# Causal attention in a fused model: operand rows reordered into 24-row loads, and the second piece of columns split first and loaded from two queues

### What is the reference?

```python
x = x + performer_layer(layernorm(x))
x = x + expert_mixture(layernorm(x))
x = x + attn_plain(layernorm(x))       # L0_attn_b
x = x + expert_mixture(layernorm(x))
x = x + attn_channel(layernorm(x))     # L1_attn_a
x = x + local_layers(layernorm(x))
x = x + attn_position(layernorm(x))    # L1_attn_b
x = x + local_layers(layernorm(x))

# in each of the three:
scores = einsum('bhid,bhjd->bhij', q, k)        # scaled; the plain one adds a bias
scores = where(j <= i, scores, -inf)
y = einsum('bhij,bhjd->bhid', softmax(scores), v)
y = y.transpose(0, 2, 1, 3).reshape(B, T, D) @ Wo
```

### What does the change do?

The DRAM scratch is laid out with the channel of a head outside the head (`s_q`: part, channel, head, token; `s_k`: channel, part, head, token), and the stores write it so. The 72 rows are ordered anew, row = 24 a + 3 d + b for part a of q, part b of k and channel d, in q and k alike. A load then fills 24 rows: three loads for q (every third row) and three for k (24 adjacent rows) in place of nine each of 8 rows. For the first quad the second piece's k is loaded by ScalarE's queue, its q by SyncE's; before, SyncE's had both. ScalarE rounds the second piece's part 1 around its issue of the first piece's k loads, ahead of the stores of v; VectorE forms the second piece's last parts ahead of all events, where before it did so after the sixth. The thresholds of the load semaphores follow the smaller number of loads.

```diff
-        loads = 18 + (24 if near else 0)
+        loads = 6 + (24 if near else 0)
...
-                return 16 * (18 if q < 2 else 18 + loads)
-
-            def load_parts(eng, q, dst, src, of, cols, sem):
-
+                return 16 * (6 if q < 2 else 6 + loads)
+
+            def load_q(eng, q, cols, sem):
+                for b in range(3):
+                    eng.dma_start(qs[b:M_ROW:3, q % 2, :, cols],
+                                  io["s_q"][:, :, 4 * q:4 * q + 4, cols].rearrange("a d h t -> (a d) h t")).then_inc(sem, 16)
+
+            def load_k(eng, q, cols, sem):
                 for a in range(3):
-                    for b in range(3):
-                        r = (3 * a + b) * DH
-                        heads = src[of(a, b), q * 32:q * 32 + 32, cols].rearrange("(h d) t -> d h t", h=4)
-                        eng.dma_start(dst[r:r + DH, q % 2, :, cols], heads).then_inc(sem, 16)
-
-            def load_q(eng, q, cols, sem):
-                load_parts(eng, q, qs, io["s_q"], lambda a, b: a, cols, sem)
-
-            def load_k(eng, q, cols, sem):
-                load_parts(eng, q, ks, io["s_k"], lambda a, b: b, cols, sem)
+                    eng.dma_start(ks[3 * DH * a:3 * DH * (a + 1), q % 2, :, cols],
+                                  io["s_k"][:, :, 4 * q:4 * q + 4, cols].rearrange("d b h t -> (d b) h t")).then_inc(sem, 16)
...
-                            sp.dma_start((io["s_q"], io["s_k"])[x][part, :, pieces[p]],
+                            to = io["s_k"][:, part] if x else io["s_q"][part]
+                            sp.dma_start(to[:, :, pieces[p]].rearrange("d h t -> h d t"),
                                          parts[:, x, part, pieces[p]]).then_inc(stored, 16)
...
                 load_q(sp, 0, pieces[1], loaded_even)
-                load_k(sp, 0, pieces[1], loaded_even)
...
-                        pe.wait_ge(first_loaded, 16 * 18)
+                        pe.wait_ge(first_loaded, 16 * 6)
...
                 round_off(1, 1)
+                round_rest(1, 0)
                 act.wait_ge(stored, 6 * 16)
                 load_k(act, 0, pieces[0], first_loaded)
+                round_rest(1, 1)
                 act.wait_ge(v_ones, 1)
                 for g in range(NG):
                     store_v(g)
-                round_rest(1, 0)
-                round_rest(1, 1)
+                act.wait_ge(stored, 12 * 16)
+                load_k(act, 0, pieces[1], loaded_even)
...
                 leave(1, 1)
+                last_part(1, 0)
+                last_part(1, 1)
                 dve.memset(mx[:], -3e38).then_inc(mx_cleared, 1)
...
                 for u in range(EVENTS_FIRST):
-                    if u == 6:
-                        last_part(1, 0)
-                        last_part(1, 1)
                     event(u)
...
-    io["s_q"] = nc.dram_tensor("s_q", (3, P, T), BF16, kind="Internal").ap()
-    io["s_k"] = nc.dram_tensor("s_k", (3, P, T), BF16, kind="Internal").ap()
+    io["s_q"] = nc.dram_tensor("s_q", (3, DH, H, T), BF16, kind="Internal").ap()
+    io["s_k"] = nc.dram_tensor("s_k", (DH, 3, H, T), BF16, kind="Internal").ap()
```

### Where does the old version spend its time?

One profiled execution on the slowest core, in us unless ns is written; L12 is line 12 of the kernel. 1 busy time (PEld: TensorE's weight loads), 2 busy tenths in 40 slices (PEclk: granted clock), 3 DMA queues, 4 the chain that ended last, 5 costly groups with the idle time before them and its releaser, 6 DMA issues. The chain is left out here.

```text
span 6048.9 us, 182928 instructions
## 1 busy us (share of the span) xinstructions
PE 5472.2 (90%) x75696; PEld 3129.3 (52%) x75696; DVE 4317.5 (71%) x6171; ACT 3658.5 (60%) x6894; POOL 2387.9 (39%) x1785
## 2 busy tenths in 40 slices
PE   8777999767998999999999995999799999999998
PEld 5423444322333666666666662333366666666665
DVE  4345666246774988888888884777488888888886
ACT  1222555333665777777777772566577777777776
POOL 3100000000000766666766760000376666666664
PEclk8888999887999999999999997899899999999999
DMA  0022110011101333333333222110133333233332
GB/s 13 11 50 27 27 27 2 8 32 26 17 17 42 78 85 81 82 81 81 83 79 92 71 71 56 20 30 1 61 84 82 86 75 93 72 88 76 85 76 57
DMA packets 221138, 336.64 MB, mean 56 GB/s; under 512 B 49330, under 2 KB 97266, under 8 KB 219282
## 3 DMA queue, kind: packets, MB, share of 16 engines
q1 hardware_dynamic: 207724, 296.40, 21.1%
q10 hardware_dynamic: 12600, 28.68, 1.9%
HBM read 80.96 MB, written 10.56 MB: 15 GB/s over the span
## 5 line engine op out<-in xcount | busy, mean ns | idle before, releaser
L953 ACT ACTIVATE s_p<-ca_s 128x512 f32<-128x512 f32 (+3 forms) x1920 | 912.6, 534 | 875.7 <-PE ca_s L829 525.8
L1769 POOL TENSOR_TENSOR ll_tm<-ll_raw,ll_tab 128x512 f32<-128x512 f32 x768 | 1114.3, 1461 | 595.0 <-ACT ll_raw L1449 593.1
L992 DVE TENSOR_REDUCE ca_mx<-ca_a 128x1 f32<-128x1024 f32 (+2 forms) x960 | 988.9, 1061 | 464.3 <-PE ca_a L829 330.3
L1757 POOL TENSOR_TENSOR ll_rp<-ll_rp,ll_tm 128x512 f32<-128x512 f32 x768 | 1043.6, 1359 | 432.9 <-DVE ll_rp L1617 402.8
L1216 PE MATMUL ll_proj<-l_qkv,ll_xs 128*128 128x512 f32 x2304 | 1174.9, 608 | 20.7 <-DMA ll_xs<-l_xa 19.0
L1617 DVE TENSOR_TENSOR ll_rp<-ll_raw,ll_tab 128x512 f32<-128x512 f32 x768 | 819.1, 1067 | 0.0
L854 PE MATMUL ca_a<-ca_k,ca_q 72*128 72x512 bf16 (+3 forms) x1920 | 579.2, 373 | 141.3 <-DMA ca_k<-s_k 116.1
L1648 DVE TENSOR_TENSOR ll_rp<-ll_rp,ll_rn 128x512 f32<-128x512 f32 x768 | 598.0, 819 | 63.2 <-ACT ll_rn L1518 61.7
L884 PE MATMUL ca_s<-ca_q,ca_k 75*128 75x512 bf16 (+3 forms) x1920 | 588.4, 363 | 13.5 <-ACT s_p L953 11.2
L871 PE MATMUL ca_o<-s_p,s_v 128*32 128x512 f32 (+3 forms) x3840 | 473.6, 566 | 65.5 <-DVE s_ot L1014 60.2
L1627 DVE TENSOR_REDUCE ll_ss<-ll_sq 128x8 f32<-128x512 f32 x768 | 519.2, 676 | 11.0 <-ACT ll_sq L1440 10.8
(11 more groups left out here) (237 smaller groups left out, 8544.2 us busy)
## 6 DMA issues: line engine op xcount, KB each, us to landing
ll_vw<-ll_vn SPq DMA_DIRECT2D x1152, 132.0 KB
ll_vw<-ll_vn SPq DMA_DIRECT2D x768, 66.0 KB
l_qkv<-l_qkv ACTq DMA_DIRECT2D x30, 512.0 KB
ll_xs<-l_xa SPq DMA_DIRECT2D x384, 32.0 KB, 1.9
lf_xs<-l_xb SPq DMA_DIRECT2D x96, 128.0 KB
ca_q<-s_q SPq DMA_DIRECT2D x81, 128.0 KB
ca_k<-s_k SPq DMA_DIRECT2D x81, 128.0 KB
l_wo<-l_wo ACTq DMA_DIRECT2D x10, 512.0 KB
```

The lines of the kernel that those rows point to most:

```text
L953: act.activation(pt[:, s % 3, h, off:GW], s_ps[:, k % 3, off:GW], ACT.Exp).then_inc(b_exp, 1)
L992: dve.tensor_reduce(mx[:, h:h + heads, i, s], scores[:, :, 0:width], AX.X, ALU.max).then_inc(event_done, 1)
L1757: pool.tensor_tensor(rp[:, par, i, :], rp[:, par, i, :], tm[:, i % 2, :], ALU.add).then_inc(rotated, 1)
L1769: pool.tensor_tensor(t, r, w.to_broadcast([P, 8, 2, LD // 2]), ALU.mult).then_inc(scaled_sin, 1)
```

### How fast was the old version?

| | before |
|---|---|
| median of 3 runs | 6043.76 us (6034.4 to 6055.34) |
| the profiled execution | 6050.99 us, span 6048.9 us |
| granted TensorE clock, mean | 0.945 of full speed |
| TensorE matmul busy | 5472.2 us (90%) |
| VectorE busy | 4317.5 us (71%) |
| ScalarE busy | 3658.5 us (60%) |
| GpSimd busy | 2387.9 us (39%) |
| DMA, mean over the span | 56 GB/s |

### What did the forecast say?

It took the chain store, load, first matmul at each attention stage's start as the bound: 64% of 126.3 us of waits is 81 us, less 6 for contention, about 75 us less: 5969 us, between 5940 and 6008.

### Did it help?

Change in run time: -1.2%.

The changed kernel took 5974.43 us (median of four, 5969.91 to 5984.79) beside 6049.55 us for the kernel before on the same chip: a ratio of 0.988, 95% interval 0.9853 to 0.9907, or about 75 us less. The profiled execution took 5978.91 us, its span is 5976.8 us (72.1 us less), and the mean granted clock is 0.951 (0.945 before).

The account below looks back on a forecast made before the run.

Parts of the forecast that it names:

- the six waits for the operand loads: Start of the three attention stages, two waits each: TensorE idle 126.3 us, nearly all of it on the path to the end.
- The earlier issue: Plain stage: with second rounding and last subtractions put ahead, the second piece's last store lands near 437, 14 us earlier.
- The transfer: Plain stage, second piece's loads: two queues each keeping their rate cut 29.0 us to about 14.5, landing near 451.5.
- its way to a slower end: Loads of 24 rows run at a third of the small ones' rate; second piece 20 us later, about 6100 us; slower 0.03.
- 64% of all waits: Plain stage's gain, some 29 us of 45.4 us, applied as the same share to all 126.3 us: 81 us.
- 6 us for contention: Contention of the loads with the earlier stores may take back 6 us of the 81 us gain.
- the forecast left about 4: Plain stage: TensorE runs out of the first group near 447.4, so about 4 us of the wait stay.

### Why was the prediction right in the time and wrong in one mechanism?

The main cause of the 75 us is that a load's rows go to more partitions that lie apart. In the kernel before, the 8 rows of each load were spread nine partitions apart, with nothing else of the change. That cut the transfer of the second piece from 29.0, 28.8 and 23.8 us to 15.1, 15.9 and 15.7 us in the three stages, and the kernel by 42 to 46 us (ratio 0.9931; 6015.2 beside 6061.62 us). Putting adjacent rows back in q's loads of 8, where they lay three apart, took it from 18.0, 18.8 and 16.0 to 25.6, 25.6 and 24.4 us. The second cause is that the second piece is split, stored and so issued earlier, worth 18 to 21 us of the sum below.

Built up in steps, by the start of the second group from the beginning of its stage, summed over three stages:

| kernel | sum, us | step, us |
|---|---|---|
| before | 165.3 | |
| new layout in DRAM alone | 161.7 | -3.6 |
| and the second split early | 140.8 | -20.9 |
| and q's rows three partitions apart, still 8 for a load | 119.4 | -21.4 |
| and 24 rows for a load | 95.7 | -23.7 |
| and the second queue (the change) | 93.9 | -1.8 |

The whole is 71.3 us; the span fell by 72.1 us. The steps "three apart" and "24 rows" together are 45 us; the spread nine apart, put alone into the kernel before, moved the same sum by 37.4. (The step "split early" also puts the channel of k outermost in the scratch. The step "three apart" also changes which rows of the scratch a load of k reads, not where they go, and k's part of the transfer became faster with it: some 2.6 of the 7.7 us in the plain stage have no shown cause.) The step "24 rows" contains the spread too (k's rows reach 24 adjacent partitions in place of 8, q's all 72), fewer loads, and 12 in place of 8 packets under 512 B for each; it was not taken apart further than that loads of 12 rows, with 12 of these packets as well, took 16.2 to 16.9 us for the second piece against 12.5 to 12.9.

Point by point:

- **That the six waits for the operand loads lie on the path** was right. They fell from 126.3 to 57.2 us, 69.1 us less, and the span followed with 72.1 us.
- **The earlier issue** was right in kind and too large. The prediction had the last store of the second piece land 14 us earlier, with its loads issued at once. From the start of the plain stage the issue of the second piece came at 18.5 us in place of 29.3, 10.8 us earlier. With the second split alone put back to its old, later place, the kernel took 5996.13 us, about 22 us more than the change. The stores of the second piece are now issued right behind the loads of the first and take 0.6 to 1.2 us each to issue in place of 0.3 to 0.4 us, which the prediction did not count; that this is what delays the issue was not tested.
- **The transfer** is the step that failed in its mechanism. The prediction divided the 29.0 us that the second piece's loads took by two, because two queues would each keep their rate, and got 14.5 us; 12.9 us were measured, so the number nearly hit, but for another reason. With the second queue taken away and the loads of 24 rows kept, the transfer took 13.5 us and the kernel 5970.56 us, no slower than the change. The Trainium skill, page "DMA: Bandwidth & Descriptors", section "Issuing engines are not separate DMA queues", says that loads started from several engines run on the same DMA engines and save only the time to issue them; the trace agrees, with 0.5 us for the second queue. The prediction gave the 24 rows no gain at all and used them only as its way to a slower end.
- **Why spread rows are faster** is shown as an effect, not in its inner working. The flat 65 GB/s of loads with 8 adjacent rows, about 130 GB/s for 8 rows three apart and about 100 GB/s for the adjacent ones behind them in the same stretch are this case's numbers. The Trainium skill, page "SBUF — State Buffer", section "Door 1: The DMA port swizzle", says that four adjacent partitions share one port of some 27 GB/s. By that figure 8 adjacent rows get about 54 GB/s, as an estimate, where 61 GB/s was the mean measured. But that is no limit for the whole train of loads: adjacent rows went at 74 GB/s in the position stage of the same kernel (1.77 MB in 23.8 us), and k's at about 100 GB/s behind q's spread ones. A run that tells ports from any other reason why adjacent rows are slow was not made, nor one that issues adjacent rows at the slower pace of spread ones.
- **The size of the gain** hit by luck in part. In the plain stage the forecast had the second group start about 29 us into the stage (issue after 14.6, transfer 14.5), and it started after 31.4 (18.5 and 12.9): the later issue cost more than the shorter transfer gave. By sharing out 64% of all waits the forecast came to 81 us, of which it took off 6 us for contention that it did not work out; the three stages gained 26.9, 25.9 and 18.6 us, 71.3 together. By the two profiles the three stages as a whole took 77.9 us less and the rest of the kernel 6 us more. The medians differ by 75.1 us, but the times of one kernel spread over 15 to 25 us, so that a hit within a few us says nothing.
- **The first piece** was left out of the sum. Its loads landed 5.20, 5.01 and 5.01 us after their issue, where it had been 9.77, 10.37 and 8.46 us. That by itself does not bring the second group forward: the first group then ends sooner and waits longer for the second piece, in the plain stage 10.30 us where the forecast left about 4.

### What carries over to other kernels?

When a load into a few partitions is slow, look at which partitions its rows go to before adding queues: an order of rows that puts the rows of one load apart, used in both operands of the product, leaves the matmul as it is, and alone brought 42 to 46 us here, where the whole change brought 75. A second queue for the same loads brought half a microsecond. A load of 8 rows with its rows apart took twice as long to issue (0.70 us against 0.34), and 18 of them took 15.1 us in the plain stage; the change's six loads of 24 rows took 12.9.

### What did the runs show of the hardware that was not expected?

- Issue time depends on the destination: nine loads of 8 adjacent rows took 3.03 us to issue, nine loads with the rows apart 6.26 us. With 18 of them the issue took 12.5 of the 15.1 us that the second piece needed.
- The packets under 512 B in the DMA view come to 8 for a load of 8 rows, 12 for one of 24 and 12 for one of 12 (144 for 18 loads, 72 for 6, 144 for 12). They can be read as one for each engine at work on a load; the packet records fit this, with 8, 12 and 12 packets in flight for most of the second piece, but don't name the engines. So read, 12 engines alone don't set the rate: with 12 rows the second piece took 16.2 us, with 24 rows 12.9 us in the plain stage.
- The layout in DRAM (the rows of a load 4 KB or 64 KB apart, the heads of a row 32 KB or 4 KB) moved the loads with 8 adjacent rows by 4.3, 1.4 and 0.0 us in the three stages.
- Fewer and larger packets did not make those loads fast: in the plain stage's second quad the new layout alone left 144 packets of 16 KB where the old one had 576 of 4 KB, and its loads took 35 us in place of 38; with the old layout and the rows nine apart, 576 packets took 16 us.
